# Two chained condition-plus-feed-forward blocks on one Trainium2 core: every engine's order written anew, GpSimd's bias addition moved, the weights' rounding and magnitudes divided between two engines

## The chip, the cores and the metric

The kernel runs on one core of a Trainium2 chip. The metric is the device time of one execution in microseconds (us). Before the change the median of three runs is 1074.61 us (1074.56 to 1075.24).

## The reference, cut to what matters

There are 64 batches of 64 rows by 512 columns, so 4096 rows of 512. Two blocks follow each other, each with a residual.

```python
def bitlinear158(x, w, b):                       # block 0
    xq = act_quant(rms_norm(x)); wq = weight_quant(w)
    return jnp.einsum('bsd,od->bso', xq, wq) + b
# weight_quant: scale = 1/mean(|w|); clip(round(w*scale), -1, 1)/scale  (one mean over the whole weight)
# act_quant: per row, scale = 127/max(|x|) (128 in block 1), round, clip
w0 = weights0[subject]; y = einsum('bct,bcd->bdt', x, w0) + bias[subject]
h = gelu(silu(bitlinear158(y, w1, b1)))          # 512 -> 2048
h = layer_norm(h, ln_g, ln_b)
x = x + bitlinear158(h, w2, b2)                  # 2048 -> 512
w0 = weights1[condition]; y = einsum('bct,bcd->bdt', x, w0)
g = silu(bitlinear(y, w_gate)) * bitlinear(y, w_up)      # 512 -> 2048 each
x = x + einsum(act_quant(fwht(g)), weight_quant(w_down)) # Walsh-Hadamard over 2048, then 2048 -> 512
```

## The kernel before

**Tiles and steps.** The rows are cut into 32 tiles of 128 rows (two batches). Five weights (W1, W2, GATE, UP, DOWN) are loaded, made ternary and turned on the chip first, each in four parts of 128x2048: a magnitude sum, the mean of the whole weight (`total_of` on TensorE, `mean_of` on VectorE), a rounding, a `clip`, eight transposes twice (`turn_weight`), and two copies out (`place`).

**What sets the order.** Each engine has one program, `step(u, i)`, a list of calls that is written out in the code and run for i = 0, 1, 2, ...; the middle steps are a hardware loop of two steps a round. In step i a call with `i - 5` works on tile i - 5. So the kernel is a software pipeline of about nine tiles deep, and each engine goes round the same cyclic list once per tile. Engines meet only at semaphores. `BANKS` says which values share each of TensorE's eight PSUM banks and in which order; a matmul waits until the value ahead of it in its bank has been read.

**One tile's way through the lists** (the number is the line of the kernel before):
- Block 0 input: `cond0` (TensorE L1372), `keep_x0`, `square_x0` (ScalarE L683, L689), `amax_x0` (VectorE L1004), `chain_x0` (GpSimd L476 to L500: six operations on 128x1 columns), `round_x0` (ScalarE L694), `turn_x0`, `take_x0` (L701), `up1` in four quarters (L1390), `scale_up1` (VectorE L1019).
- Hidden row: `silu_h`, `gelu_h`, `square_h` (ScalarE L706, L710, L717), `mean_h` and `rstd_h` (GpSimd L507; L515, L519), `centre` and `norm` (VectorE L1029, L1039: 128x2048, two inputs in SBUF each), `square_v` (ScalarE L723), `amax_v` (L1044), `chain_h` (GpSimd L527 to L551), `round_h` (ScalarE L728), `turn_h` (TensorE, two halves), `take_h` (ScalarE L735, two halves), `second` (L1455, four quarters). `residual_bias` (GpSimd L467, 128x512, two inputs in SBUF) adds b2 to the second copy of x, and `residual1` (VectorE L1055) adds that to the product.
- Block 1: `cond1` (L1407), `keep_x1` (ScalarE L742), `amax_x1` (VectorE L1060), `chain_x1` (GpSimd; parts 0 to 4 are L560, L564, L568, L575, L582; part 2 gives the factor that `round_x1` uses), `round_x1` (ScalarE L746), `turn_x1`, `take_x1` (VectorE L1067), `gate` and `up2` (L1390, four quarters each), `silu_gate` (ScalarE L757), `gate_up` (VectorE L1075), `turn_inter`, `take_inter` (L766), `had128` (L1443), `keep_low` (L787).
- Walsh-Hadamard and down: `butterfly1` (VectorE L1087, L1088), `butterfly2` to `butterfly4` (VectorE L999 addition and L1000 subtraction, 128x1024, two inputs in SBUF each), `amax_y` (L1105), `chain_out` (GpSimd L592 to L607), `round_y` (ScalarE L792), `turn_y`, `take_y` (L776), `down` (L1455; its first quarter has a small matmul, L1478, ahead), `residual2` (L1117), and the store.

**Weights before the change.** ScalarE takes parts 0, 1 and 2 of each weight's magnitudes (L660) and all 20 roundings (L665); VectorE takes the magnitudes of part 3 (L952).

Of the kernel before, what the change touches and what calls it, by code (L numbers as in the profile page):

```python
# [5 lines left out]
ALU = mybir.AluOpType  # L6
# [10 lines left out]
MAGIC = 1.5 * 2.0**23  # L17
# [6 lines left out]
def adaln_ffn_kernel(  # L24
# [34 lines left out]
    LOOP_FROM, LOOP_TO, LAST = 10, TILES, TILES + 8  # L59
# [22 lines left out]
    with ExitStack() as ctx:  # L82
# [70 lines left out]
        def c(name, par):  # L153
# [63 lines left out]
        w_abs = sem("w_abs")  # L217
        w_abs_last = sem("w_abs_last")
# [4 lines left out]
        w_rounded = sem("w_rounded")  # L223
# [62 lines left out]
        SLOT = [0, 1, 2, 1, 2]  # L286

# [23 lines left out]
        def _(sp):  # L311
# [1357 lines left out]
```

## Time and profile before

| | before |
|---|---|
| median of 3 runs | 1074.61 us |
| the profiled execution | 1075.66 us, of which its span is 1073.9 us |
| TensorE matmul busy | 939.6 us (87%) |
| TensorE weight loads busy (beside the matmuls) | 559.2 us (52%) |
| VectorE busy | 942.6 us (88%) |
| ScalarE busy | 934.9 us (87%) |
| GpSimd busy | 476.7 us (44%) |
| mean granted TensorE clock, share of full speed | 0.963 |
| moved to and from HBM | 51.79 MB in the data queue, 13.9% of 16 DMA engines' span |

Busy time is the time in which an engine had at least one instruction running. Waits, branches and DMA issues are not in it. Three engines lie within one per cent of each other, so the shares alone name no bound: which wait ends last is read from the chain, and separately for the filling stretch, the middle and the emptying one.

### The profile page before, as it was taken

How to read it: one execution, taken by the hardware profiler on the slowest of the kernel's cores; microseconds unless marked ns; L12 is line 12 of the kernel's file. 1: busy time of each engine (PE TensorE's matmuls, PEld its weight loads, DVE VectorE, ACT ScalarE, POOL GpSimd, SP SyncE). 2: the span in 40 equal slices, each digit the busy share in tenths (PEclk: the TensorE clock that was granted, in tenths of full speed). 3: DMA queues.
4: the chain of work that ended last, by engine and by line, in shares of the span. 5: the costliest groups of instructions: out<-in, count | busy, mean ns of one | idle time of the engine just before them, and what ended most of it. 6: DMA issues, size and time to landing. Idle time of an engine off the chain costs nothing.

```text
span 1073.9 us, 19675 instructions
## 1 busy us (share of the span) xinstructions
PE 939.6 (87%) x5886; PEld 559.2 (52%) x5886; DVE 942.6 (88%) x960; ACT 934.9 (87%) x1076; POOL 476.7 (44%) x814
## 2 busy tenths in 40 slices
PE   1553599999999999999999999999999999998973
PEld 1441355555555555555555555555555555555541
DVE  2885679999999999999999999999999999998654
ACT  6986889999999999999999999999999999998541
POOL 0023436454454555555545454545555555544110
PEclk9976799999999999999999999999999999999986
DMA  9672000111010001000000011100110100000000
GB/s 360 242 282 108 2 23 24 33 33 34 33 32 32 32 32 32 31 31 12 30 29 25 32 32 32 32 32 32 32 32 32 32 32 22 22 12 20 11 10 10
DMA packets 32490, 52.27 MB, mean 49 GB/s; under 512 B 12228, under 2 KB 12484, under 8 KB 31044
## 3 DMA queue, kind: packets, MB, share of 16 engines
q1 hardware_dynamic: 32452, 51.79, 13.9%
q8 instruction: 20, 0.33, 0.1%
q14 instruction: 18, 0.15, 0.0%
HBM read 43.39 MB, written 8.39 MB: 48 GB/s over the span
## 4 chain that ended last, share of the span: by engine, by line
ACT 33%; issue 24%; PE 18%; POOL 8%; DVE 7%; ACTq 1%; POOLq 0%; DVEq 0%
PE pB L1455 6%; ACT arena L706 5%; ACT scratch L717 5%; ACT arena L757 4%; PE pB L1443 4%; DVE arena L1039 4%; ACT L710 4%; ACT arena L792 4%; PE pB L1378 3%; POOL col L515 2%; ACT hq_t L735 2%; PE pB L1407 2%; PE pB L1390 2%; ACT xq_t L701 2%; ACT arena L710 1%
## 5 line engine op out<-in xcount | busy, mean ns | idle before, releaser
L1390 PE MATMUL pB<-gate_up_t,xq_t 128*128 128x512 bf16 x1024 | 233.0, 381 | 2.3 <-DVE xq_t L1067 1.9
L1390 PEld LDWEIGHTS pB<-gate_up_t,xq_t 128*128 128x128 bf16 x1024 | 100.0, 98 | 125.1 <-DVE xq_t L1067 3.3
L1378 PE MATMUL pB<-ident,arena 128*128 128x128 f16 (+1 forms) x1520 | 144.2, 238 | 23.6 <-ACT arena L792 23.6
L1378 PEld LDWEIGHTS pB<-ident,arena 128*128 128x128 f16 (+1 forms) x1520 | 122.2, 113 | 52.3 <-ACT arena L792 31.1
L1455 PE MATMUL pB<-w_t,hq_t 128*128 128x512 bf16 x512 | 132.4, 382 | 14.3 <-ACT hq_t L735 14.2
L1443 PEld LDWEIGHTS pB<-had,arena 128*128 128x128 f32 x1024 | 130.8, 194 | 24.9 <-issue 15.9
L1390 PE MATMUL pB<-w_t,xq_t 128*128 128x512 bf16 x512 | 132.0, 381 | 3.4 <-DVE down_t L1019 2.3
L1443 PE MATMUL pB<-had,arena 128*128 128x128 f32 x1024 | 131.1, 277 | 0.3 <-ACT low_half L787 0.3
L1455 PE MATMUL pB<-down_t,arena 128*128 128x512 bf16 x512 | 129.9, 388 | 0.0
L507 POOL TENSOR_SCALAR col<-col 128x1 f32<-128x1 f32 x32 | 32.6, 1020 | 206.0 <-ACT arena L710 197.3
L1039 DVE SCALAR_TENSOR_TENSOR arena<-arena,col,lnb_rows 128x2048 f32<-128x2048 f32 x31 | 103.7, 3346 | 19.6 <-POOL col L519 19.5
L999 DVE TENSOR_TENSOR arena<-arena 128x1024 f32<-128x1024 f32 x96 | 116.6, 1215 | 0.5
L1000 DVE TENSOR_TENSOR arena<-arena 128x1024 f32<-128x1024 f32 x96 | 116.3, 1212 | 0.0
L1019 DVE SCALAR_TENSOR_TENSOR arena<-pB,col,b_rows 128x512 f32<-128x512 f32 x124 | 91.6, 740 | 8.5 <-PE pB L1390 8.5
L728 ACT ACTIVATE arena<-arena,col 128x2048 f32<-128x2048 f32 x31 | 62.1, 2004 | 37.3 <-POOL col L544 37.3
L757 ACT ACTIVATE arena<-pB,col 128x512 f32<-128x512 f32 x128 | 81.5, 686 | 13.1 <-PE pB L1390 12.7
L1455 PEld LDWEIGHTS pB<-w_t,hq_t 128*128 128x128 bf16 x512 | 47.5, 98 | 72.2 <-ACT hq_t L735 19.9
L1075 DVE TENSOR_TENSOR arena<-arena,pB 128x512 f32<-128x512 f32 x128 | 81.5, 678 | 1.1 <-ACT arena L757 0.7
L776 ACT ACTIVATE arena<-pB,powers 128x1024 bf16<-128x1024 f16 x64 | 71.1, 1113 | 9.1 <-PE pB L1378 9.1
L792 ACT ACTIVATE arena<-arena,col 128x2048 f32<-128x2048 f32 x32 | 64.4, 2013 | 15.0 <-POOL col L600 14.8
L766 ACT ACTIVATE arena<-pB 128x512 f32<-128x512 f32 x128 | 72.7, 594 | 2.4 <-PE pB L1378 2.3
L1029 DVE SCALAR_TENSOR_TENSOR arena<-arena,col,g_rows 128x2048 f32<-128x2048 f32 x31 | 72.6, 2343 | 1.9 <-ACT scratch L717 1.9
(128 smaller groups left out, 1840.9 us busy)
## 6 DMA issues: line engine op xcount, KB each, us to landing
x<-in_x_dram SPq DMA_DIRECT2D x32, 256.0 KB, 2.8
xb<-in_x_dram SPq DMA_DIRECT2D x32, 256.0 KB, 2.8
out_dram<-arena SPq DMA_DIRECT2D x32, 256.0 KB, 2.0
gate_up_t<-in_L_ffn_w_dram SPq DMA_DIRECT2D x4, 1024.0 KB, 9.0
arena<-in_L_ffn_w_dram SPq DMA_DIRECT2D x4, 1024.0 KB, 13.9
arena<-in_L_ffn_w_gate_dram SPq DMA_DIRECT2D x4, 1024.0 KB, 19.7
arena<-in_L_ffn_w_up_dram SPq DMA_DIRECT2D x4, 1024.0 KB, 5.7
arena<-in_L_ffn_w_down_dram SPq DMA_DIRECT2D x4, 1024.0 KB, 6.8
```

What stands on the lines that cost most here:

```text
L757: nc.scalar.activation(inter[:, n * D:(n + 1) * D], bank("gate", n)[:, :], ACT.Silu, scale=c("dg", tile % 2)).then_inc(silu1_ready, 1)
L766: nc.scalar.activation(inter_t[:, 4 * n:4 * n + 4, :].rearrange("p h t -> p (h t)"), bank("inter", n)[:, :], ACT.Copy).then_inc(it_ready[n ...
L792: nc.scalar.activation(fly1, fly1, ACT.Copy, scale=c("yq", tile % 2), bias=MAGIC_LOW)\
L999: nc.vector.tensor_tensor(s, a, b, ALU.add).then_inc(fly_done, 1)
L1000: nc.vector.tensor_tensor(d, a, b, ALU.subtract).then_inc(fly_done, 1)
L1019: nc.vector.scalar_tensor_tensor(hid_of(u, tile)[:, cols], bank("up1", n)[:, :], c("d0", tile % 2), b1_rows[:, cols], ALU.mult, ALU.add).t ...
L1039: nc.vector.scalar_tensor_tensor(h, h, c("rstd", tile % 2), lnb_rows[:, :], ALU.mult, ALU.add)\
L1075: nc.vector.tensor_tensor(inter[:, cols], inter[:, cols], bank("up2", n)[:, :], ALU.mult)\
L1378: last = nc.tensor.transpose(dst[:, b * P:(b + 1) * P], src[:, (first + b) * P:(first + b + 1) * P], eye[:, :])
L1390: last = nc.tensor.matmul(dst[:, :], x_t[:, k, :], w_t[:, k, n * D:(n + 1) * D], start=(k == 0), stop=(k == KD - 1))
L1443: last = nc.tensor.matmul(bank("had", n)[:, b * P:(b + 1) * P], inter_t[:, 4 * n + b, :], had[:, :], start=(b == 0), stop=(b == 3), skip_g ...
L1455: last = nc.tensor.matmul(dst[:, :], x_t[:, k, :], w_t[:, k, :], start=(k == 0 and w_t is not down_t), stop=(k == KI - 1))
```

## The change

All five `step` lists and `BANKS` are replaced. The hardware loop starts at step 12 instead of 10, and one step is added at the end, since the store now stands first in the list of the DMA queue. The arithmetic on each value is the same, but for one thing: a rounding may now be done by VectorE instead of ScalarE.

```diff
-    LOOP_FROM, LOOP_TO, LAST = 10, TILES, TILES + 8
+    LOOP_FROM, LOOP_TO, LAST = 12, TILES, TILES + 9
...
-            (("total", 0, 0), ("weight", 30, 5), ("up1", 1, 4), ("weight", 9, 1), ("had", 2, 7), ("weight", 23, 2), ("weight", 36, 6), ("h", 1, 5)),
+            (("gate", 2, 7), ("weight", 15, 3), ("total", 0, 0), ("gate", 3, 7), ("weight", 27, 5), ("weight", 1, 0), ("weight", 35, 6), ("had", 0, 7), ("total", 3, 3), ("weight", 30, 5), ("sums", 0, 7), ("weight", 37, 6), ("weight", 12, 2)),
...
+        MAGNITUDES = {"act": ((W1, 1), (W1, 0), (W1, 3), (W1, 2), (W2, 0), (W2, 2), (W2, 1), (W2, 3), (GATE, 0), (GATE, 2), (GATE, 3), (UP, 1), (UP, 2), (UP, 3), (DOWN, 1), (DOWN, 0), (DOWN, 2), ),
+                      "dve": ((GATE, 1), (UP, 0), (DOWN, 3), ),}
+        ROUNDINGS = {"act": ((W1, 1), (W1, 3), (W2, 2), (W2, 0), (W2, 3), (GATE, 0), (GATE, 2), (GATE, 1), (GATE, 3), (UP, 0), (UP, 3), (DOWN, 3), (DOWN, 2), ),
+                     "dve": ((W1, 0), (W1, 2), (W2, 1), (UP, 1), (UP, 2), (DOWN, 0), (DOWN, 1), ),}
...
+            def round_weight(k, n):
+
+                dve.wait_ge(w_scaled, k + 1)
+                nc.vector.tensor_scalar(raw_part(k, n), raw_part(k, n), wcol[:, k, 2:3], MAGIC, ALU.mult, ALU.add)\
+                    .then_inc(w_rounded["dve"], 1)
...
-                dve.wait_ge(w_rounded, CHUNKS * k + n + 1)
+                for engine, parts in ROUNDINGS.items():
+                    if (k, n) in parts:
+                        dve.wait_ge(w_rounded[engine], issued(ROUNDINGS, engine, [(k, n)]))
...
-                if has(u, i - 3):
-                    chain_x0(u, i - 3, 1)
-                    chain_x0(u, i - 3, 2)
...
+                if has(u, i - 7):
+                    chain_x1(u, i - 7, 4)
+                if has(u, i - 5):
+                    residual_bias(u, i - 5)
```

ScalarE thus has 17 magnitude passes instead of 15 and 13 roundings instead of 20; VectorE has 3 magnitudes instead of 5 and 7 roundings instead of none.

**GpSimd, the bias addition, in an unrolled step.** `xb<-xb,b_rows` is `residual_bias`. Before, it stands behind `rstd_h` (L515, L519):

```order
L515 TENSOR_SCALAR col<-col 128x1
L519 TENSOR_TENSOR col<-col,powers 128x1
L467 TENSOR_TENSOR xb<-xb,b_rows 128x512
L607 TENSOR_SCALAR col<-col,wcol 128x1
L476 TENSOR_SCALAR col<-col 128x1
L527 TENSOR_SCALAR col<-col 128x1
```

After, it stands behind `chain_h` (L555 is its fifth operation) and ahead of `chain_x1` (parts 0, 1 and 2 are L571, L575 and L579; L511 is the sixth operation of `chain_x0`):

```order
L555 TENSOR_SCALAR col<-col 128x1
L593 TENSOR_SCALAR col<-col,wcol 128x1
L478 TENSOR_TENSOR xb<-xb,b_rows 128x512
L571 TENSOR_SCALAR col<-col 128x1
L575 TENSOR_TENSOR col<-col,powers 128x1
L511 TENSOR_SCALAR col<-col,wcol 128x1
L579 TENSOR_SCALAR col<-col 128x1
```

The bias addition has moved from the place ahead of VectorE's `norm` to the place behind the last operation that `round_h` waits for, and L511 now stands between parts 1 and 2 of `chain_x1`.

**ScalarE, from `square_v` to the next `silu_h`, in an unrolled step.** Before (L728 is `round_h`, L742 `keep_x1`, L735 `take_h`, L746 `round_x1`, L706 `silu_h`):

```order
L723 ACTIVATE scratch,col<-arena 128x2048
L787 ACTIVATE low_half<-pB 128x512
L766 ACTIVATE arena<-pB 128x512 x2
L728 ACTIVATE arena<-arena,col 128x2048
L742 ACTIVATE xc<-pB 128x512
L787 ACTIVATE low_half<-pB 128x512
L694 ACTIVATE xc<-xc,col 128x512
L735 ACTIVATE hq_t<-pB 128x1024
L701 ACTIVATE xq_t<-pB 128x512
L746 ACTIVATE xc<-xc,col 128x512
L706 ACTIVATE arena<-arena 128x2048
```

After (L742 is now `round_h`, L756 `keep_x1`, L708 `round_x0`, L749 `take_h`, L720 `silu_h`, L760 `round_x1`):

```order
L737 ACTIVATE scratch,col<-arena 128x2048
L780 ACTIVATE arena<-pB 128x512
L801 ACTIVATE low_half<-pB 128x512
L708 ACTIVATE xc<-xc,col 128x512
L780 ACTIVATE arena<-pB 128x512
L742 ACTIVATE arena<-arena,col 128x2048
L756 ACTIVATE xc<-pB 128x512
L801 ACTIVATE low_half<-pB 128x512
L715 ACTIVATE xq_t<-pB 128x512
L749 ACTIVATE hq_t<-pB 128x1024 x2
L720 ACTIVATE arena<-arena 128x2048
L760 ACTIVATE xc<-xc,col 128x512
```

`round_x0` has moved in front of `round_h`, both halves of `take_h` stand together in front of `silu_h`, and `round_x1` has moved behind `silu_h`.

**VectorE, around `amax_x1` (L1075 after), in an unrolled step after.** L1102 and L1103 are the two passes of `butterfly1`, L1014 and L1015 those of `butterfly2` and `butterfly3`, L1082 is `take_x1`:

```order
L1075 TENSOR_REDUCE col<-xc 128x1
L1102 TENSOR_TENSOR arena<-low_half,pB 128x512
L1103 TENSOR_TENSOR arena<-low_half,pB 128x512
L1014 TENSOR_TENSOR arena<-arena 128x2x512
L1015 TENSOR_TENSOR arena<-arena 128x2x512
L1014 TENSOR_TENSOR arena<-arena 128x4x256
L1015 TENSOR_TENSOR arena<-arena 128x4x256
L1082 TENSOR_SCALAR xq_t<-pB 128x512
```

Before, a `scale_up1` (L1019) stands between the second half of `butterfly1` and `butterfly2`, and `take_x1` between `butterfly2` and `butterfly3`; both have moved, so four two-input passes now follow each other.

On TensorE, from `turn_y` to `turn_h`, the list before is `turn_y` 0, `up1` 2, `turn_y` 1, `down` 0, `had128` 0, `down` 1, `turn_inter` 3, `down` 2 and 3, `had128` 1 and 2, `cond1`, `had128` 3, `turn_h` 0. After, it is `turn_y` 0 and 1, `up2` 3, `down` 0, `had128` 0, `down` 1, `up1` 3, `down` 2, `turn_inter` 3, `down` 3, `had128` 1 and 2, `cond1`, `turn_x0`, `had128` 3, `turn_h` 0 and 1.

## Rows read from the trace of the kernel before

**Rows 1.** By stretch: busy PE, PEld, DVE, ACT, POOL; granted clock; DMA share; GB/s.

```profile
0.00:83.30 83.30, 35.83 (x292) 27.27 (x293) 52.94 (x77) 65.46 (x56) 7.43 (x26) 0.90 0.80 297
83.30:196.90 113.60, 79.40 (x494) 45.81 (x492) 85.31 (x91) 93.79 (x103) 55.11 (x83) 0.85 0.10 33
196.90:940.10 743.20, 721.30 (x4499) 425.63 (x4497) 711.55 (x703) 699.15 (x834) 380.56 (x650) 1.00 0.09 30
```

**Rows 2.** Timeline of ScalarE, `silu_h` of tiles 4 and 31: start, length.

```profile
196.91 1.92 ACT L706 ACTIVATE arena<-arena 128x2048 f32<-128x2048 f32 x1
...
967.93 1.90 ACT L706 ACTIVATE arena<-arena 128x2048 f32<-128x2048 f32 x1
```

**Rows 3.** The chain that ended last, through two tiles: start, length, piece.

```profile
596.91 1.72 ACT arena L706
...
611.30 0.62 PE pB L1378 x8
...
620.30 1.11 PE pB L1407 x2
...
625.27 1.72 ACT arena L706
...
653.88 1.72 ACT arena L706
```

**Rows 4.** Timeline of all engines around `centre`, `norm` and `residual_bias`.

```profile
608.94 2.35 DVE L1029 SCALAR_TENSOR_TENSOR arena<-arena,col,g_rows 128x2048 f32<-128x2048 f32 x1
...
611.67 1.27 POOL L467 TENSOR_TENSOR xb<-xb,b_rows 128x512 f32<-128x512 f32 x1
...
611.73 3.35 DVE L1039 SCALAR_TENSOR_TENSOR arena<-arena,col,lnb_rows 128x2048 f32<-128x2048 f32 x1 [0.44 <-POOL col L519]
```

**Rows 5.** Waits from 196.9 to 940.1 us: total, times, longest.

```profile
ACT arena L728 <- POOL col L544: 32.1, 26, 1.5
...
ACT arena L776 <- PE pB L1378: 6.8, 26, 0.3
```

**Rows 6.** Timeline of TensorE, the parts that the new order joins.

```profile
605.30 3.62 PE L1390 MATMUL pB<-gate_up_t,xq_t 128*128 128x512 bf16 x16
...
621.24 1.05 PE L1443 MATMUL pB<-had,arena 128*128 128x128 f32 x8
622.13 0.61 PE L1378 MATMUL pB<-ident,arena 128*128 128x128 f16 x8
```

**Rows 7.** Timeline of all engines while emptying: `amax_x1`, `butterfly2`, parts 2 and 3 of `chain_x1`.

```profile
994.08 0.69 DVE L1060 TENSOR_REDUCE col<-xc 128x1 f32<-128x512 f32 x1 [0.42 <-ACT xc L742]
...
996.03 0.19 POOL L568 TENSOR_SCALAR col<-col 128x1 f32<-128x1 f32 x1 [0.20 <-POOL col L564]
...
996.06 1.23 DVE L999 TENSOR_TENSOR arena<-arena 128x1024 f32<-128x1024 f32 x1
...
996.20 2.28 POOL L575 TENSOR_SCALAR col<-col,wcol 128x1 f32<-128x1 f32 x1
```

**Rows 8.** Timeline of all engines while filling: part 3 of `chain_x1` and `butterfly2`.

```profile
167.76 2.83 POOL L575 TENSOR_SCALAR col<-col,wcol 128x1 f32<-128x1 f32 x1
...
168.11 1.20 DVE L999 TENSOR_TENSOR arena<-arena 128x1024 f32<-128x1024 f32 x1
```

**Rows 9.** ScalarE's groups from 0 to 83.3 us: count, busy, mean ns, idle before.

```profile
L665 ACT ACTIVATE arena<-arena,wcol 128x2048 f32<-128x2048 f32 x12 | 23.4, 1988 | 1.4 <-DVE wcol L963 1.4
L660 ACT ACTIVATE low_half<-arena 128x2048 bf16<-128x2048 f32 x8 | 15.2, 1898 | 2.8 <-DMA arena<-in_L_ffn_w_up_dram 2.4 <-ACT low_half L660 0.4
L665 ACT ACTIVATE gate_up_t<-gate_up_t,wcol 128x2048 f32<-128x2048 f32 x4 | 7.7, 1992 | 0.3 <-DVE wcol L963 0.3
```

**Rows 10.** VectorE's clip of a weight part, the whole program.

```profile
L969 DVE TENSOR_SCALAR arena<-arena 128x2048 f16<-128x2048 f32 x16 | 19.3, 1217 | 2.0 <-ACT arena L665 2.0
```

**Rows 11.** ScalarE's `silu_gate` and `take_y`, the whole program.

```profile
L757 ACT ACTIVATE arena<-pB,col 128x512 f32<-128x512 f32 x128 | 81.5, 686 | 13.1 <-PE pB L1390 12.7
L776 ACT ACTIVATE arena<-pB,powers 128x1024 bf16<-128x1024 f16 x64 | 71.1, 1113 | 9.1 <-PE pB L1378 9.1
```

More of the change, by code:

```diff
@@ new lines, in step @@
+                if has(u, i - 5):
+                    silu_h(u, i - 5)
+                if has(u, i - 7):
+                    round_x1(u, i - 7)
+                if has(u, i - 5):
+                    gelu_h(u, i - 5)
+                if first(u, i - 2):
+                    magnitude(GATE, 2)
+                if has(u, i - 7):
+                    silu_gate(u, i - 7, 0)
+                if first(u, i - 1):
+                    round_weight(W1, 3)
+                if first(u, i - 4):
+                    round_weight(UP, 0)
@@ L857, in step @@
                 if has(u, i - 8):
-                    round_y(u, i - 8)
+                    take_y(u, i - 8, 1)
+                if first(u, i - 3):
+                    magnitude(UP, 2)
+                if has(u, i - 7):
+                    take_inter(u, i - 7, 1)
+                if first(u, i - 6):
+                    round_weight(DOWN, 2)
+                if has(u, i - 5):
+                    square_v(u, i - 5)
+                if first(u, i - 1):
+                    magnitude(W2, 1)
@@ L1207, in step @@
+                if first(u, i - 3):
+                    place(W2, 3, 1)
+                if first(u, i - 2):
+                    place(W2, 2, 0)
+                if first(u, i - 3):
+                    place(GATE, 0, 0)
+                    place(GATE, 0, 1)
+                if has(u, i - 4):
+                    scale_up1(u, i - 4, 1)
                 if has(u, i - 7):
@@ L1219, in step @@
                     gate_up(u, i - 7, 2)
+                if first(u, i - 1):
+                    place(W1, 2, 1)
+                if first(u, i):
+                    clip(W1, 1)
+                if has(u, i - 5):
+                    centre(u, i - 5)
+                if first(u, i - 1):
+                    place(W1, 3, 0)
+                if has(u, i - 5):
+                    norm(u, i - 5)
                 if has(u, i - 3):
                     amax_x0(u, i - 3)
-                if has(u, i - 5):
-                    centre(u, i - 5)
@@ L1261, in step @@
+                if first(u, i - 1):
+                    place(W1, 3, 1)
                 if first(u, i - 5):
```

806 lines of the change are left out of this document (385 added, 421 removed).

## The prediction

> **What bounds the kernel now.** I read the views from coarse to fine. The busy time by stretch [rows 1] says that the program has three parts. Up to 83.3 us, when `silu_h` of tile 0 starts, ScalarE is busy 65.5 us, VectorE 52.9 and TensorE 35.8; from there to 196.9 us (`silu_h` of tile 4) the pipeline fills; then it runs level at full granted clock, and in the 743.2 us up to 940.1 TensorE is busy 97%, VectorE 96% and ScalarE 94%. The reader should see that no engine is full there, although all three are nearly so: something goes round between them.
>
> The starts of `silu_h` [rows 2] give the period. From tile 4 to tile 31 they lie 771.02 us apart, 27 periods of 28.56 us. Behind the last one come 106.0 us to the end of the span at 1073.9.
>
> The chain of waits [rows 3] shows what the period is made of. The two `silu_h` at 596.91 and 625.27 are 28.36 us apart. In between, ScalarE alone carries the chain until `round_y` ends and the transposes of `turn_y` start at 611.30 (14.39 us); then TensorE carries it to the end of `cond1`, 620.30 + 1.11 = 621.41 (10.11 us); then ScalarE again from `keep_x1` to the next `silu_h` (3.86 us). The next tile takes 28.61 us (to 653.88) and goes another way: through `square_h`, `rstd_h`, `norm`, `square_v`, `chain_h` and `round_h`. So two rings of almost equal length bound the kernel, and the new order has to shorten both.
>
> The second ring contains a collision. `centre` and `norm` do the same kind of work on 128x2048, but `centre` takes 2.35 us and `norm` 3.35 [rows 4]. `residual_bias` started 0.06 us ahead of that `norm` and took 1.27 us. The two engines exclude each other there, which costs VectorE 1.00 us a tile.
>
> The page "SBUF — State Buffer" of the Trainium skill, section "SBUF: two separate sides", says that VectorE operations with two SBUF inputs and GpSimd operations share a port pair under an exclusive lock for a whole instruction. By that rule `norm` would be late by 1.27 - 0.06 = 1.21 us; the trace has 1.00.
>
> **The change, part by part.**
>
> *The bias addition.* It now follows the last operation of `chain_h`, when `round_h` starts. By VectorE's new order it runs beside `residual1`, `scale_up1` and the first half of `butterfly1`, which read PSUM, and not beside `norm`. VectorE's busy time per tile falls by 1.0 us, from 27.3 (711.55 us over 743.2, times 28.56) to 26.3. `residual1` needs the sum only a step later. If it slipped onto `butterfly2`, the 1.0 us would come back there.
>
> *The second ring.* `gate_up` 2 now stands ahead of `centre`. After `square_h` come two quarters of `silu_gate`, `gate_up` 2, `centre` and `norm`, 1.2 + 0.8 + 2.35 + 0.3 + 2.35 = 7.0 us. ScalarE meanwhile has three quarters of `silu_gate` at 0.69 and two `take_y` at 1.11 [rows 11], `round_y` at about 2.0 like every 128x2048 pass, `keep_x0`, two `take_inter` and `square_x0` at about 0.6 each, some 8.7 us with the short wait for `take_y`. The ring through `norm` no longer closes first; with 3.35 in place of 2.35 it would come within 0.7 us of it. What remains of it is ScalarE's wait for `chain_h` ahead of `round_h`, 32.1 us in 26 tiles, 1.23 each [rows 5]. There, 0.6 us of `round_x0` now stands in front of `round_h`, so 0.6 is left. ScalarE's sum per tile: busy 26.9 (699.15 / 743.2 x 28.56), 0.26 for `take_y` (6.8 us in 26), 0.6: 27.8 us.
>
> *The first ring.* From `silu_h` to the end of `round_y` half a `take_h` and a quarter of `silu_gate` leave, `round_x1` enters: 14.39 less some 1.0, i.e. 13.4. Then TensorE: to the end of `cond1` the list is that of before with one product of four matmuls more (16 take 3.62 us [rows 6], so 0.9), 11.0 us at most; the 10.11 hold about 0.5 us of gaps, so 10.5 at least. But the ring now returns through `turn_h` instead of `cond1`: `turn_x0` 0.2, `had128` 3 0.9 and `turn_h` 0 0.6 [rows 6], and 0.2 to hand over. Then both `take_h`, 2.0 us. Sum 13.4 + (10.5 to 11.0) + 1.9 + 2.0 = 27.8 to 28.3. I take the lower end, since `turn_y` stands in one piece now and `up2` 3, `up1` 3 have their inputs long before.
>
> *The third ring.* `amax_x1` is followed on VectorE by `butterfly1`, 2, 3, `take_x1`, 4, `scale_up1`, `amax_y`, then GpSimd's `chain_out`, then `round_y`: by their durations 14.9 us from `keep_x1`, then 1.9 for `round_y`, 10.5 to 11.0 to the end of `cond1`, 0.3: 27.6 to 28.1. It is as long as the others.
>
> So the period is **27.8 us**, bounds 27.2 (ScalarE's 26.9 and one small wait) and 28.4. Over 27 periods the gain is 27 x 0.76 = 20.5 us.
>
> *The weights.* Up to `silu_h` of tile 0 ScalarE has 16 roundings and 14 magnitudes before [rows 9] (two groups of three magnitudes are not shown); after, by its list, 11 and 14. Five roundings at 1.99 us start to end, 1.9 start to start, are 9.5 us. The price on VectorE is not in the trace: 128x2048 float32 to float32, one input. It lies between the `clip` of 1.22 us [rows 10] and the two-input `centre` of 2.35; I take 1.22, the nearer form. Four of them (W1 0 and 2, W2 1, UP 1) come by then, 4.9 to 9.4 us, against two magnitudes fewer; VectorE is idle 30 of these 83.3 us, so they lie beside ScalarE. ScalarE's idle 17.8 us (83.3 - 65.5) I set at 12 to 18: the waits for loads and scales stay (2.8 and 1.7 us in [rows 9]), and the first pass now waits for the second part of W1. So `silu_h` of tile 0 starts at 56.0 + 12 to 18 = 68 to 74; I take 71, a gain of 12.3 us.
>
> *Filling.* From there to tile 4 it was 113.6 us with ScalarE busy 93.8. The count of weight passes left on ScalarE is the same (five), now three magnitudes and two roundings. Four collisions of 1.0 go, and `clip` no longer stands between `centre` and `norm`; the bounds are 4 and 14 us of gain, I take 9.
>
> *Emptying.* The lists hold the same work, ring by ring: 106.0 us, within 2.
>
> **Sum.** 71 + (113.6 - 9) = 175.6; 27 x 27.8 = 750.6; 106.0: span 1032.2 us, against 1073.9. The profiled execution took 1075.66 us, the median of the runs 1074.61, 0.7 above the span; so **1033 us**.
>
> **Rivals.**
>
> *A, slower: the factor of `round_x1` starves behind the butterflies.* Part 2 of `chain_x1` now comes behind another small operation and just as `butterfly2` starts. In the emptying stretch `butterfly2` followed `butterfly1` directly, as it now always does: it started 1.98 us after `amax_x1` [rows 7], part 2 at 1.95 us came through, and part 3 right behind it took 2.28 us, over both passes [rows 7]; in another place the same operation took 2.83 [rows 8]. After the change the place of the first is taken by L511 and that of the held one by part 2: it would end 1.98 + 2.4 = 4.4 us after `amax_x1`, and `round_x1`, 4.6 us of ScalarE's work later, would just not wait. That is my main case. If L511 itself is held over both passes, part 2 is held over `butterfly3` too and ends 2.4 us later: the period is about 29.9 us, 175.6 + 27 x 29.9 + 106.7 = 1090 us. It decides from a wait of 1.5 us per tile (27 x 1.5 = 41). For it: the one of 2.83 us had begun 0.35 us ahead of the pass that held it [rows 8]. Against it: the one at 1.95 us came through with 0.03 us to spare [rows 7], and L511 would have 0.2.
>
> *B, half of that.* The same in one of the loop's two steps, or the bias addition slipping onto `butterfly2`: period 28.9 and 28.8, 1063 us.
>
> *C, the steady part gains nothing:* a bank or a hand-over not seen here closes a ring at 28.5 us; only the filling gains: 1052 us.
>
> *D, better:* all rings come out at ScalarE's busy time, 27.0 us, and the filling as far as I can count it (167 us to tile 4): 1003 us.
>
> **How the numbers follow.** Main case 0.62, with its own range 1012 to 1050 (period 27.2 to 28.3, tile 4 at 168 to 186 us). A 0.12, B 0.12, C 0.08, D 0.04, anything else that ends at no gain or slower 0.02. The range that leaves out A, D and the last, 0.18 in all, is 1010 to 1066. The three runs before lie within 0.06%; 0.2%, 2.1 us, is about what a measurement of this kernel can tell from no change. Faster: main, B, C and D, 0.86; slower: A and half of the last, 0.13; the same: 0.01.
>
> **What would show it.** `norm` at 2.35 us beside `centre`, and `residual_bias` still near 1.3 us. Starts of `silu_h` 27.8 us apart, the first near 71 us, that of tile 4 near 176. ScalarE's wait ahead of `round_h` near 0.6 us a tile. `round_x1` without a wait: if ScalarE waits there for part 2 of `chain_x1` (L579) for more than a few tenths, and that operation or L511 shows 2 us or more across a butterfly, A or B holds. VectorE's rounding at 1.2 us. I am wrong if the chain goes through another engine than ScalarE and TensorE in the middle stretch, or if tile 0 is not reached by 75 us.

## The result, and the profile after

The changed kernel takes 1044.35 us (median of 4 runs, 1042.43 to 1045.14), the kernel before in the same comparison 1074.92 us (1074.56 to 1076.51). The ratio is 0.971, 95% interval 0.9693 to 0.9727: 30.6 us faster. The forecast was 1033 us in a range of 1010 to 1066. The profiled execution took 1045.14 us, of which its span is 1043.3.

By stretch, cut at `silu_h` of tiles 0, 4 and 31 (busy PE, PEld, DVE, ACT, POOL; granted clock; DMA share; GB/s), against [rows 1]:

```profile
0.00:73.60 73.60, 31.45 (x249) 23.42 (x250) 47.65 (x71) 55.77 (x51) 7.46 (x26) 0.86 0.88 331
73.60:181.04 107.44, 84.41 (x532) 50.01 (x542) 91.02 (x103) 94.27 (x105) 41.83 (x81) 0.87 0.12 38
181.04:939.29 758.25, 738.63 (x4584) 433.82 (x4664) 716.19 (x729) 727.64 (x861) 365.70 (x669) 1.00 0.10 30
939.29:1043.30 104.01, 72.16 (x428) 42.58 (x432) 65.49 (x66) 50.51 (x60) 24.99 (x40) 0.86 0.03 12
```

The starts of `silu_h` (now L720) cut the time into the four terms of the forecast's sum:

| us | before | forecast | after | gain forecast | gain measured |
|---|---|---|---|---|---|
| to `silu_h` of tile 0 | 83.3 | 71 | 73.6 | 12.3 | 9.7 |
| tile 0 to tile 4 | 113.6 | 104.6 | 107.4 | 9.0 | 6.2 |
| 27 periods, tile 4 to 31 | 771.0 | 750.6 | 758.25 | 20.5 | 12.8 |
| the rest | 106.0 | 106.0 | 104.0 | 0 | 2.0 |

So the period is 758.25 / 27 = 28.08 us, where the forecast had 27.8 and [rows 2] had 28.56. Of the 11.1 us by which the span was missed, the period makes 7.6, the filling 2.8, the start 2.6 and the emptying -2.0.

The first ring of the forecast, for one tile (timelines of ScalarE and TensorE: `silu_h`, `round_y` L806, `cond1` L1429, `take_h` L749, the next `silu_h`):

```profile
602.77 1.91 ACT L720 ACTIVATE arena<-arena 128x2048 f32<-128x2048 f32 x1
...
614.33 2.01 ACT L806 ACTIVATE arena<-arena,col 128x2048 f32<-128x2048 f32 x1
...
626.27 1.10 PE L1429 MATMUL pB<-x,cw 128*128 128x512 f32 x2
...
629.10 1.94 ACT L749 ACTIVATE hq_t<-pB 128x1024 bf16<-128x1024 f16 x2
630.92 1.92 ACT L720 ACTIVATE arena<-arena 128x2048 f32<-128x2048 f32 x1
```

`centre` (L1044), `norm` (L1054) and the bias addition (L478) in the same place of the loop, from the timeline of all engines (start, length), against [rows 4]:

```profile
614.52 2.34 DVE L1044 SCALAR_TENSOR_TENSOR arena<-arena,col,g_rows 128x2048 f32<-128x2048 f32 x1
616.97 2.35 DVE L1054 SCALAR_TENSOR_TENSOR arena<-arena,col,lnb_rows 128x2048 f32<-128x2048 f32 x1
...
625.77 1.29 POOL L478 TENSOR_TENSOR xb<-xb,b_rows 128x512 f32<-128x512 f32 x1
```

The collision is gone and the addition costs what it did. Two waits of ScalarE are left in the middle (total, times, longest), against [rows 5]: ahead of `round_h` (L742) for `chain_h`, 0.60 us a tile, as forecast, and ahead of `take_y` (L790) for TensorE's transposes (L1400), 0.26:

```profile
ACT arena L742 <- POOL col L555: 15.6, 26, 0.6
...
ACT arena L790 <- PE pB L1400: 6.7, 26, 0.3
```

The factor of `round_x1` (L760) comes through (GpSimd, L511 and parts 2 and 3 of `chain_x1`, L579 and L586):

```profile
629.86 0.27 POOL L511 TENSOR_SCALAR col<-col,wcol 128x1 f32<-128x1 f32 x1
630.09 1.21 POOL L579 TENSOR_SCALAR col<-col 128x1 f32<-128x1 f32 x1
631.27 1.24 POOL L586 TENSOR_SCALAR col<-col,wcol 128x1 f32<-128x1 f32 x1
...
632.72 0.72 ACT L760 ACTIVATE xc<-xc,col 128x512 f32<-128x512 f32 x1
```

L511 starts 0.16 us ahead of `butterfly2` (630.02) and passes; part 2 is held over one pass and ends at 631.30. ScalarE's `round_x1` starts 1.80 us after `silu_h` does, at 632.72 for this tile: 1.4 us to spare, no wait.

VectorE's rounding (L965) is the one new kind of work, 1.28 us where 1.22 was taken. Up to 73.6 us it has two groups, five roundings together, where the forecast counted four:

```profile
L965 DVE TENSOR_SCALAR arena<-arena,wcol 128x2048 f32<-128x2048 f32 x3 | 3.8, 1277 | 0.0
L965 DVE TENSOR_SCALAR gate_up_t<-gate_up_t,wcol 128x2048 f32<-128x2048 f32 x2 | 2.6, 1282 | 0.0
```

### The profile page after: what moved, and what is told of

It is laid out like the page before. It is cut to its first block and busy times, and to the rows that moved or that the text cites. A ratio compares the mean times of both kernels' runs of the same rounds, so it can differ in the third digit from the quotient of the medians.

```text
span 1043.3 us, 19418 instructions
## 1 busy us (share of the span) xinstructions
PE 926.6 (89%) x5789; PEld 549.8 (53%) x5886; DVE 920.3 (88%) x965; ACT 928.2 (89%) x1073; POOL 440.0 (42%) x814
## 5 line engine op out<-in xcount | busy, mean ns | idle before, releaser
L1412 PE MATMUL pB<-gate_up_t,xq_t 128*128 128x512 bf16 x991 | 236.1, 382 | 9.4 <-DVE xq_t L1082 6.6
L1400 PE MATMUL pB<-ident,arena 128*128 128x128 f16 (+1 forms) x1520 | 130.0, 239 | 16.6 <-ACT arena L806 15.7
L1400 PEld LDWEIGHTS pB<-ident,arena 128*128 128x128 f16 (+1 forms) x1520 | 120.4, 113 | 32.4 <-ACT arena L806 16.1
L1465 PE MATMUL pB<-had,arena 128*128 128x128 f32 x1024 | 132.3, 277 | 0.2 <-ACT arena L771 0.2
L1465 PEld LDWEIGHTS pB<-had,arena 128*128 128x128 f32 x1024 | 124.7, 192 | 14.3 <-ACT arena L771 5.0
L1477 PE MATMUL pB<-down_t,arena 128*128 128x512 bf16 x483 | 126.7, 385 | 1.8 <-issue 0.3
L1477 PE MATMUL pB<-w_t,hq_t 128*128 128x512 bf16 x481 | 119.9, 380 | 4.6 <-ACT hq_t L749 2.7
L1014 DVE TENSOR_TENSOR arena<-arena 128x1024 f32<-128x1024 f32 x96 | 117.3, 1222 | 3.1
L1015 DVE TENSOR_TENSOR arena<-arena 128x1024 f32<-128x1024 f32 x96 | 116.6, 1215 | 0.0
L771 ACT ACTIVATE arena<-pB,col 128x512 f32<-128x512 f32 x128 | 84.0, 681 | 15.5 <-PE pB L1412 15.1
L1412 PEld LDWEIGHTS pB<-w_t,xq_t 128*128 128x128 bf16 x512 | 47.9, 99 | 86.3 <-ACT arena L771 26.0
L487 POOL TENSOR_SCALAR col<-col 128x1 f32<-128x1 f32 x32 | 14.4, 449 | 185.6 <-ACT scratch L703 185.6
L780 ACT ACTIVATE arena<-pB 128x512 f32<-128x512 f32 x128 | 77.7, 609 | 5.4 <-PE pB L1400 5.4
L742 ACT ACTIVATE arena<-arena,col 128x2048 f32<-128x2048 f32 x31 | 62.1, 2003 | 20.8 <-POOL col L555 20.8
L790 ACT ACTIVATE arena<-pB,powers 128x1024 bf16<-128x1024 f16 x64 | 71.1, 1113 | 10.1 <-PE pB L1400 10.1
L806 ACT ACTIVATE arena<-arena,col 128x2048 f32<-128x2048 f32 x32 | 64.4, 2011 | 16.0 <-POOL col L611 15.9
L1054 DVE SCALAR_TENSOR_TENSOR arena<-arena,col,lnb_rows 128x2048 f32<-128x2048 f32 x31 | 72.9, 2351 | 3.2
```

The costliest lines, as they stand in the source:

```text
L771: nc.scalar.activation(inter[:, n * D:(n + 1) * D], bank("gate", n)[:, :], ACT.Silu, scale=c("dg", tile % 2)).then_inc(silu1_ready, 1)
L780: nc.scalar.activation(inter_t[:, 4 * n:4 * n + 4, :].rearrange("p h t -> p (h t)"), bank("inter", n)[:, :], ACT.Copy).then_inc(it_ready[n ...
L790: nc.scalar.activation(hq1_t[:, 8 * n:8 * n + 8, :].rearrange("p k t -> p (k t)"), bank("y", n)[:, :].bitcast(F16), ACT.Relu, scale=-1.0, ...
L1014: nc.vector.tensor_tensor(s, a, b, ALU.add).then_inc(fly_done, 1)
L1015: nc.vector.tensor_tensor(d, a, b, ALU.subtract).then_inc(fly_done, 1)
L1054: nc.vector.scalar_tensor_tensor(h, h, c("rstd", tile % 2), lnb_rows[:, :], ALU.mult, ALU.add)\
```

## Experiments

Each was timed in three rounds beside the kernel before. The columns are the times at which `silu_h` starts in the profiled execution, the period from tile 4 to tile 31, and the median:

| kernel | tile 0 | tile 4 | tile 31 | period | median us |
|---|---|---|---|---|---|
| before | 83.31 | 196.91 | 967.93 | 28.56 | 1074.9 |
| after | 73.60 | 181.04 | 939.29 | 28.08 | 1044.35 |
| e1 before, bias addition moved | 84.57 | 195.20 | 959.80 | 28.32 | 1064.85 |
| e2 after, bias addition back | 72.67 | 183.07 | 941.03 | 28.07 | 1047.32 |
| e3 after, roundings on ScalarE | 76.14 | 192.12 | 950.04 | 28.07 | 1057.84 |
| e4 `square_v` early | 71.56 | 178.64 | 936.90 | 28.08 | 1043.25 |
| e5 `silu_gate` 1 early | 71.37 | 178.39 | 936.36 | 28.07 | 1044.0 |
| e6 both | 72.81 | 180.82 | 938.92 | 28.08 | 1044.46 |
| e7 and `round_y` early | 72.11 | 180.40 | 964.47 | 29.04 | 1070.59 |
| e8 one operation ahead of part 2 | 72.06 | 179.54 | 937.84 | 28.09 | 1043.39 |
| e9 e4, a `had128` behind `cond1` | 73.03 | 182.28 | 970.97 | 29.21 | 1079.53 |
| e10 e9, W1's start as before | 71.62 | 180.51 | 967.42 | 29.15 | 1077.93 |
| e11 after, `turn_x0` ahead of `cond1` | 73.08 | 180.53 | 934.79 | 27.94 | 1040.35 |
| e12 two operations ahead of part 2 | 70.93 | 178.45 | 992.78 | 30.16 | 1100.94 |

The start varies between runs of one and the same list: the ten kernels that begin as the changed one does (all but before, e1, e3 and e10) reach tile 0 at 70.9 to 73.6 us. The period is steadier: the changed kernel, e2 to e6 and e8, all with different lists, lie between 28.07 and 28.09 us, so it tells more than the medians.

### The bias addition alone, in both orders (e1, e2)

```diff
 # e1, GpSimd
                 if has(u, i - 5):
                     mean_h(u, i - 5)
+                    residual_bias(u, i - 5)
...
                     rstd_h(u, i - 5, 1)
-                    residual_bias(u, i - 5)
```

> The kernel before, with only the bias addition moved: from behind rstd_h to behind mean_h, where VectorE runs amax_y. Theory (the collision costs VectorE 1.00 us a tile, but a second ring of 28.36 us lies just under the one of 28.61): norm falls from 3.35 to 2.35 us, the period only from 28.56 to about 28.3 to 28.4, so 27 x 0.2 = 5 us in the middle and up to 4 us while filling: 1065 us (1062 to 1070). Rival (the collision is what sets the period): 27 x 1.0 + 4 = 31 us less, 1044 us. Second rival (GpSimd's addition costs VectorE as much beside amax_y): amax_y longer by about 1 us, 1072 to 1078 us.

Ratio to before 0.9897 (0.9881 to 0.9914), 1064.85 us. In the groups of VectorE (count, busy, mean ns, idle before) `norm` is at its short length, and `amax_y`, which the addition now runs beside, is not longer than the 2.3 us that such a reduction takes elsewhere:

```profile
L1105 DVE TENSOR_REDUCE col<-arena 128x1 f32<-128x2048 f32 x32 | 73.2, 2286 | 1.1
L1039 DVE SCALAR_TENSOR_TENSOR arena<-arena,col,lnb_rows 128x2048 f32<-128x2048 f32 x31 | 73.0, 2354 | 20.5 <-POOL col L519 20.4
...
L1044 DVE TENSOR_REDUCE col<-arena 128x1 f32<-128x2048 f32 x31 | 70.5, 2274 | 0.0
```

VectorE is freed of 1.00 us a tile, the period gains only 0.24 (28.56 to 28.32): it falls to the length of the first ring of [rows 3], 28.36 us. The chain of e1 goes through that ring in one tile (`turn_y` at 606.51 to the end of `cond1` at 616.63) and in the next through `square_v` and `chain_h`, no longer through `norm`.

```diff
 # e2, GpSimd
                     rstd_h(u, i - 5, 1)
+                    residual_bias(u, i - 5)
...
                     chain_x1(u, i - 7, 4)
-                if has(u, i - 5):
-                    residual_bias(u, i - 5)
```

> The changed kernel, with only the bias addition put back behind rstd_h. Theory (after the change ScalarE's own list sets the period of 28.08 us, and square_v starts 1.5 us after norm has ended): norm takes 3.35 us again, VectorE's busy time rises by 1.0 us a tile, the period stays at 28.1, filling loses up to 4 us: 1044 to 1048 us. Rival (the moved addition is where the gain comes from): 27 x 1.0 + 4 = 31 us more, 1075 us.

1047.32 us, ratio 0.973 (0.9714 to 0.9747), the period unchanged at 28.07; filling takes 110.4 us instead of 107.4. So the moved addition is worth 3.0 us in the new order by the medians. By stretch it is 3.0 while filling, where e1 has the same (113.6 to 110.6), and some 2 while emptying: behind tile 31 come 106.1 us in e2 against 104.0, and in e1 103.6 against 106.0 (the other lists with a period of 28.07 to 28.09 lie between 103.7 and 105.0). (In the profiled executions tile 0 came 0.9 us earlier in e2, so that the spans differ by 3.8.)

In the middle the new order hides the collision. It comes in two forms, in tiles that follow each other (timeline of VectorE and GpSimd; L1043 is `centre` here, L1053 `norm`):

```profile
616.31 1.28 POOL L478 TENSOR_TENSOR xb<-xb,b_rows 128x512 f32<-128x512 f32 x1
616.32 3.42 DVE L1043 SCALAR_TENSOR_TENSOR arena<-arena,col,g_rows 128x2048 f32<-128x2048 f32 x1
619.84 2.35 DVE L1053 SCALAR_TENSOR_TENSOR arena<-arena,col,lnb_rows 128x2048 f32<-128x2048 f32 x1
...
644.38 2.35 DVE L1043 SCALAR_TENSOR_TENSOR arena<-arena,col,g_rows 128x2048 f32<-128x2048 f32 x1
644.51 3.35 POOL L478 TENSOR_TENSOR xb<-xb,b_rows 128x512 f32<-128x512 f32 x1
646.84 3.18 DVE L1053 SCALAR_TENSOR_TENSOR arena<-arena,col,lnb_rows 128x2048 f32<-128x2048 f32 x1
```

When the addition starts 0.01 us ahead, `centre` takes 1.07 us more; when it starts 0.13 us behind, it is held until `centre` is through and then costs `norm` 0.83.

The page "SBUF — State Buffer" of the Trainium skill, section "SBUF: two separate sides", says that whichever of the two starts first keeps the shared ports for its whole instruction, and names VectorE operations with two SBUF inputs. These rows agree in the order of events. By that rule `centre` would lose 1.27 us in the first form, and `norm` in the second the 1.02 for which the addition still runs when `norm` starts (646.84 to 647.86). The losses are 1.07 and 0.83, 0.2 less in both, as in [rows 4] (1.00 where 1.21 would follow).

`amax_y`, with one input, is not held in e1.

### The roundings (e3)

```diff
-        ROUNDINGS = {"act": ((W1, 1), (W1, 3), (W2, 2), (W2, 0), (W2, 3), ...
-                     "dve": ((W1, 0), (W1, 2), (W2, 1), (UP, 1), (UP, 2), (DOWN, 0), (DOWN, 1), ),}
+        ROUNDINGS = {"act": ((W1, 0), (W1, 1), (W1, 2), (W1, 3), (W2, 2), (W2, 1), (W2, 0), (W2, 3), ...
+                     "dve": ()}
```

> The changed kernel, with the seven roundings of VectorE given back to ScalarE, the orders otherwise as changed. Theory (up to silu_h of tile 0 ScalarE's list sets the end): four roundings at 1.9 us come by then, so tile 0 at 73.6 + 7.6 = 81 us, and three more while filling, of which a part falls into waits: 1052 to 1058 us. Rival (loads set the start; the 17.8 us in which ScalarE is idle take the roundings in): tile 0 at 74 to 76 us, 1045 to 1048 us.

1057.84 us, ratio 0.9836 (0.9819 to 0.9852). The sum is the theory's, the place is not: tile 0 comes 2.5 us later, filling takes 8.5 us more (116.0 against 107.4). Five roundings stood ahead of tile 0, not the four that were expected. ScalarE is busy 64.9 us there instead of 55.8, 9.1 more, and its waits took in 6.6 of it, as the rival had it; the filling paid instead. Of its 8.5 us, 8.2 lie between tiles 1 and 2 (25.3 to 33.4): two more roundings stand on ScalarE there (3.8 us), a `clip` that VectorE has ahead of `centre` waits for them, and ScalarE's wait for `norm` grows from 0.68 to 5.08 us.

### What closes the loop at 28.08 us (e4 to e7, e9, e11)

```diff
 # e4, ScalarE
+                if has(u, i - 5):
+                    square_v(u, i - 5)
                 if has(u, i - 7):
                     take_inter(u, i - 7, 1)
-                if has(u, i - 5):
-                    square_v(u, i - 5)
```

> The changed kernel, with ScalarE's square_v moved ahead of the second take_inter, so that chain_h starts 0.5 us earlier. Theory (the period of 28.08 us is ScalarE's own: 26.95 busy, 0.60 ahead of round_h, 0.26 ahead of take_y, 0.27 between instructions): the wait ahead of round_h falls to about 0.1, the period to 27.6, 27 x 0.5 = 13 us: 1031 us (1029 to 1036). Rival (the rings through TensorE, 27.3 us busy a tile, or through VectorE are as long and take over): the wait turns up elsewhere on ScalarE, the period stays at 28.0 to 28.1: 1042 to 1045 us.

1043.25 us, the period 28.08 as before the edit: the rival. ScalarE's wait ahead of `round_h` went and came back one instruction later, ahead of `keep_x1`, for TensorE's `cond1` (L1429):

```profile
ACT xc L756 <- PE pB L1429: 13.4, 26, 0.9
```

So ScalarE's own list was not the bound. The chain that ended last now runs through TensorE's stretch from `up1` 2 to `cond1` and back through ScalarE; ahead of it stands the wait for the bank that `up1` 2 shares with `gate` 1.

```diff
 # e5 (alone) and e6 (with e4), ScalarE
+                if has(u, i - 7):
+                    silu_gate(u, i - 7, 1)
                 if has(u, i - 5):
                     square_h(u, i - 5)
-                if has(u, i - 7):
-                    silu_gate(u, i - 7, 1)
```

> The changed kernel, with ScalarE's silu_gate 1 moved ahead of square_h. The PSUM bank that up1 2 writes is the one that gate 1 was in, so TensorE's up1 2 waits 0.45 us a tile for silu_gate 1. Theory (two rings of 28.05 us bind at once: ScalarE's own through chain_h, and cond1 - keep_x1 - silu_gate 1 - up1 2 - cond1 through this bank): the wait of up1 2 goes, ScalarE's 0.60 us ahead of round_h stays, the period stays at 28.05: 1042 to 1046 us. Rival (TensorE alone binds, ScalarE's wait follows from it): the period falls to 27.6 to 27.9, 1032 to 1040 us.

> The edits of the last two kernels together: square_v ahead of the second take_inter, and silu_gate 1 ahead of square_h; each alone leaves the period at 28.05. Theory (two rings bind at once): with both shortened the period falls to that of the next ring, round_y - turn_y - cond1 - keep_x1 - round_y, 16.9 us on ScalarE and 10.8 to 11.0 on TensorE, 27.75 to 27.9 us: 27 x 0.2 = 5 us less, 1037 to 1041 us. Rival (TensorE's 27.3 us of work with small gaps is the bound): 28.0, 1042 to 1045 us.

1044.0 and 1044.46 us, periods 28.07 and 28.08. In e5 the wait of `up1` 2 falls from 11.2 us in 26 tiles to 2.3, in e6 ScalarE's ahead of `round_h` is gone as well, and the period doesn't move, together or apart, so "two rings bind at once" falls too. In e6 the chain shows what is left (start, length, piece; L806 is `round_y`, L1400 the transposes, L1429 `cond1`):

```profile
614.31 1.90 ACT arena L806
616.21 0.05 issue
616.26 1.07 PE pB L1400 x16
...
626.18 1.04 PE pB L1429 x2
...
628.40 0.91 PE pB L1400 x16
...
629.88 1.02 ACT hq_t L749
630.90 1.80 ACT arena L720
```

`round_y` to `turn_y`, TensorE with hardly a gap to the end of `cond1` (616.26 to 627.22, 10.96 us) and on to `turn_h`, then `take_h` and `silu_h`: this is the first ring of the forecast.

```diff
 # e7, on top of e6, ScalarE
-                if has(u, i - 3):
-                    keep_x0(u, i - 3)
                 if has(u, i - 8):
                     round_y(u, i - 8)
+                if has(u, i - 3):
+                    keep_x0(u, i - 3)
```

> The last kernel, with round_y also moved ahead of keep_x0 on ScalarE, so that turn_y comes 0.6 us earlier and take_y waits behind one pass more. Theory (the third ring in line is the one through round_y and turn_y): the period falls to 27.5 to 27.65, ScalarE's 26.95 busy, 0.27 between instructions and up to 0.4 of waits: 1031 to 1036 us. Rival (another ring, that of amax_y and chain_out on the way to round_y, has no 0.5 us to give): ScalarE waits ahead of round_y, the period of the last kernel stays.

1070.59 us, period 29.04: neither. `keep_x0` (L697) empties the bank that `turn_inter` 1 writes next, and TensorE now waits for it:

```profile
PE pB L1400 <- ACT xc L697: 28.5, 26, 1.3
```

It tells nothing on the ring, but prices a bank: two passes of ScalarE changed places, and 1 us a tile is lost.

```diff
 # e9, on top of e4, TensorE
                     had128(u, i - 7, 1)
-                    had128(u, i - 7, 2)
                 if has(u, i - 6):
                     cond1(u, i - 6)
+                if has(u, i - 7):
+                    had128(u, i - 7, 2)
```

> The kernel with square_v early, and on TensorE the third product of had128 (0.9 us) moved from in front of cond1 to behind it. Theory (after square_v's move two rings still bind at 28.05 us, both on TensorE's stretch that ends with cond1: from up1 2, and from turn_y; the stretch from turn_y to the end of cond1 is 11.0 us of work without gaps, not 10.5): the stretch loses 0.9 us, up to 0.2 of which a wait of cond1 for residual2's bank may take back, ScalarE's wait ahead of keep_x1 (0.46) goes, and the period falls to 27.6 to 27.8, 27 x 0.35 = 9 us: 1033 to 1038 us. Rival (TensorE's whole list of 27.3 us with its gaps binds): 1041 to 1045 us. Second rival (butterfly1, which now waits for that product, makes amax_y late and round_y wait): 1044 to 1055 us.

1079.53 us, period 29.21, above every expectation. `cond1` did not come earlier, since it waits for `residual1`, which VectorE can do only behind `residual2` (which reads the buffer of x that `residual1` writes next), which needs the last `down`. Behind `cond1` the product that was moved (L1465) now stands ahead of `turn_h`, so that ScalarE waits for `turn_h` ahead of `take_h` (L749), 0.8 us a tile, which lies on the first ring; and VectorE's `butterfly1` (L1102) waits for the product too:

```profile
DVE arena L1102 <- PE pB L1465: 36.2, 23, 1.6
...
ACT hq_t L749 <- PE pB L1400: 20.7, 26, 0.8
...
PE pB L1429 <- DVE x L1070: 22.8, 25, 1.3
```

So of the 1.13 us by which the period grew, some 0.8 are the product's new place on the ring. And the two products that stood ahead of `cond1` had nearly covered the 1.75 us from the last `down` through VectorE to `cond1`.

```diff
 # e11, the changed kernel, TensorE
+                if has(u, i - 3):
+                    turn_x0(u, i - 3)
                 if has(u, i - 6):
                     cond1(u, i - 6)
-                if has(u, i - 3):
-                    turn_x0(u, i - 3)
```

> The changed kernel, with TensorE's turn_x0 (four transposes, 0.22 us) moved from behind cond1 to in front of it. Theory (TensorE's stretch from turn_y to the end of cond1, 11.0 us of work without gaps, is part of a ring that binds at 28.05 us with no slack): the period rises by about 0.2 us, 27 x 0.2 = 6 us: 1048 to 1052 us. Rival (only ScalarE's ring through chain_h binds in the changed kernel, and TensorE has slack in front of cond1): no change, 1042 to 1045 us.

1040.35 us (1039.3 to 1041.87), ratio 0.9678 (0.9661 to 0.9696), period 27.94: faster, which neither had. The theory was that 0.22 us more ahead of `cond1` costs 0.22. But that place had a small hole, the wait for `residual1` (which e9 had shown): `cond1` starts 9.93 us behind the end of `round_y` in the changed kernel (616.34 to 626.27) and 10.04 in e11, so `turn_x0` fell half into the hole, and `turn_h` (L1400, x16), which no longer has `turn_x0` between itself and `cond1`, starts 12.03 and 11.84 us behind that end:

```profile
628.37 1.06 PE L1400 MATMUL pB<-ident,arena 128*128 128x128 f16 x16
```

```profile
611.44 2.02 ACT L806 ACTIVATE arena<-arena,col 128x2048 f32<-128x2048 f32 x1
...
623.50 1.08 PE L1429 MATMUL pB<-x,cw 128*128 128x512 f32 x2
...
625.30 1.06 PE L1400 MATMUL pB<-ident,arena 128*128 128x128 f16 x16
```

On ScalarE `take_h` (L749) follows `take_x0` (L715) after 0.65 us in the changed kernel and after 0.48 in e11:

```profile
628.45 0.60 ACT L715 ACTIVATE xq_t<-pB 128x512 bf16<-128x512 f16 x1
629.10 1.94 ACT L749 ACTIVATE hq_t<-pB 128x1024 bf16<-128x1024 f16 x2
```

```profile
625.66 0.60 ACT L715 ACTIVATE xq_t<-pB 128x512 bf16<-128x512 f16 x1
626.14 1.96 ACT L749 ACTIVATE hq_t<-pB 128x1024 bf16<-128x1024 f16 x2
```

The 0.17 us is too short for the list of waits, but it is the place where the ring closes: taking it away moved the period by 0.15, where taking away 0.60 (e4) and 0.45 us (e5) elsewhere moved nothing. Over 27 periods that is 4.0 us, as much as the medians differ. The four runs of e11 (1039.3 to 1041.87) all lie below the four of the changed kernel (1042.43 to 1045.14).

### The slower rival (e8, e12)

```diff
 # e8, GpSimd; e12 also puts part 3 ahead of part 2, and round_x1 waits for both
+                if has(u, i - 6):
+                    chain_h(u, i - 6, 5)
                 if has(u, i - 7):
                     chain_x1(u, i - 7, 2)
                     chain_x1(u, i - 7, 3)
-                if has(u, i - 6):
-                    chain_h(u, i - 6, 5)
```

> The changed kernel, with GpSimd's sixth operation of chain_h (L562) moved ahead of part 2 of chain_x1, so that two small operations stand between parts 1 and 2. Tests the slower rival of the forecast. Theory (which operation is held, and over how many passes, goes by its place against butterfly2, 3 and 4): L562 then takes 1.2 us, part 2 1.24 and part 3 2.34; part 2 ends 1.2 us later than now, round_x1 has 1.5 us to spare and does not wait: 1042 to 1046 us. Rival (L562 is held over both passes wherever it stands): part 2 ends 3.6 us later, round_x1 waits 2.1 us, period 30, 1095 us.

> The changed kernel, with L562 and part 3 of chain_x1 both moved ahead of part 2, the factor of round_x1. Prices the slower rival of the forecast. Theory (an operation on GpSimd that meets butterfly2 or butterfly3 is held for one pass or for both, 1.2 or 2.3 us): L562 takes 2.3 us, part 3 another 2.3, part 2 slips through between or behind, and ends 2.2 us after round_x1 could start; the period rises to 30 to 30.5 us and the time to 1097 to 1112 us. Worse (part 2 is held over butterfly4 as well): period 32.5 us, 1165 us. Rival (a held operation costs ScalarE nothing, since round_x1 has other work around it): 1042 to 1046 us.

e8: 1043.39 us, no change. The time is the theory's, the holds are not: L562 is held over both passes, as the rival had it, and part 2 then slips through between `butterfly2` and `butterfly3`, ending 0.13 us ahead of `round_x1` (631.25):

```profile
628.62 2.34 POOL L562 TENSOR_SCALAR col<-col,wcol 128x1 f32<-128x1 f32 x1
630.93 0.19 POOL L579 TENSOR_SCALAR col<-col 128x1 f32<-128x1 f32 x1
```

e12: 1100.94 us, ratio 1.0246 (1.0225 to 1.0266). Behind L562 (2.36 us) and part 3 (1.30, where 2.3 was expected), part 2 takes 1.17, and ScalarE waits for it ahead of `round_x1`:

```profile
ACT xc L760 <- POOL col L579: 45.1, 25, 2.1
```

So the rival's mechanism is real and its price as worked out (period 29.9 and 1090 us forecast for a late factor; 30.16 and 1101 here). It did not strike, by 1.4 us a tile.

### The start (e10)

The magnitudes of W1 as before the change: parts 0 to 2 on ScalarE, part 3 on VectorE.

```diff
-        MAGNITUDES = {"act": ((W1, 1), (W1, 0), (W1, 3), (W1, 2), (W2, 0), ...
-                      "dve": ((GATE, 1), (UP, 0), (DOWN, 3), ),}
+        MAGNITUDES = {"act": ((W1, 0), (W1, 1), (W1, 2), (W2, 0), ...
+                      "dve": ((W1, 3), (GATE, 1), (UP, 0), (DOWN, 3), ),}
```

> The last kernel, with the magnitudes of W1 as before the change: parts 0, 1, 2 on ScalarE, part 3 on VectorE, which is idle then. Theory (ScalarE's idle time at the start is the wait of 7.0 us for the second part of W1 and one of 2.1 us): its first pass starts near 6.2 instead of 9.0 us and one pass of 1.9 us leaves, so silu_h of tile 0 comes 2 to 4 us earlier than 72 us, and the time falls by as much. Rival (the loads of the weights that follow set tile 0): ScalarE waits for W2 or UP instead, tile 0 at 71 to 73 us, no change against the last kernel.

1077.93 us against 1079.53 for e9. The first pass starts at 6.26 instead of 8.93 us, yet the first rounding only at 19.84 instead of 20.62: ScalarE waits for loads 9.5 us up to there (4.26, 0.68, 1.19 and 3.36) instead of 9.0 (6.93 and 2.10), so the earlier start only spreads the same wait. Tile 0 is at 71.62, inside the spread of 70.9 to 73.6: what the order is worth stays open.

## Why the prediction was right, and where it missed

- **The collision.** Right: `norm` at 2.35, the addition at 1.29, VectorE's busy time 716.19 / 27 = 26.5 us a tile (26.3 forecast). The forecast did not price what the move alone is worth; e2 does: 3 us, in the filling and the emptying, and none in the middle.
- **The second ring.** Right: it no longer closes first. Even with the collision (e2) the period stays.
- **The first ring.** The step that failed is the term of TensorE between `turn_y` and the end of `cond1`: the forecast bounded it by 10.5 and 11.0 us and took "the lower end". Measured from the silu_h at 602.77: 13.57 to the end of `round_y` (13.4 forecast), 11.03 to the end of `cond1`, 1.73 to `take_h` (1.9), 1.82 for both `take_h` (2.0); together 28.15. With 11.0 in place of 10.5 the forecast's own sum would have been 28.3. Of the 0.5 us that it called gaps in the 10.11 of [rows 3], nothing was gained: the stretch is work but for the hole of some 0.1 us ahead of `cond1` that e11 found, with two products covering VectorE's `residual2` and `residual1` there (e9). The term was 0.5 too short and the other three together 0.2 too long; the period came out 0.28 longer, 7.6 us over 27 of them.
- **What shortened the period.** Piece by piece, [rows 3] had 14.39, 10.11 and 3.86 us, and the new ring has 13.57, 11.03 and 3.55: the extra product on TensorE took back what ScalarE's new order gave, and the way back from `cond1` to `silu_h` is shorter. The period fell by 0.48 us. The moved addition alone gives 0.24 of it in the old order (e1). The new lists and `BANKS` give all of it without the moved addition (e2), and also without the divided roundings (e3). Which step of a list does it was not tried.
- **ScalarE's sum.** Its terms hold, 26.95 busy, 0.60 and 0.26 of waits, 27.81; but it was no period: the same sum for the kernel before, 26.9 + 1.23 + 0.26 = 28.4, already fell 0.2 short of 28.56, in pieces too short for the list of waits.
- **The third ring.** It has room: GpSimd's `chain_out` ended 0.69 us before `round_y` started (613.64, 614.33).
- **The weights.** ScalarE's busy time up to tile 0 came out as counted (55.8 us, 56.0 forecast). Its idle time was set at 15 us of 12 to 18 and stayed at 17.8, as before: the first pass waits 7.0 us for its part of W1 where it waited 4.2, and all waits for loads up to there are 11.0 us where they were 12.0. The profiled execution is also the latest of the ten with this start, which reach tile 0 from 70.9 us on, so part of these 2.6 us is chance.
- **Filling.** 6.2 us of gain in the bounds of 4 to 14, 9 taken. Collisions gave 3.0 where 4 were counted; the remaining 5 were a guess and came to 3.2. The roundings act here more than at the start (e3), which the forecast, counting passes, had not seen. Why tile 3 still comes 29.47 us after tile 2 was not tried.
- **Emptying.** 2.0 us shorter than said, at the edge of its bounds. The forecast took no collision out of it, yet the moved addition is worth about as much there in both orders (e1, e2). Only one `norm`, 1.0 us, meets the addition in that stretch before the change, so half of the 2.0 is unexplained.
- **The chain.** The forecast said it is wrong if the chain leaves ScalarE and TensorE in the middle. The chain of the changed kernel is followed back only to 959 us; those of e4 and e6 in the middle are of ScalarE and TensorE alone.
- **Rivals.** A, slower, is real (e12) and was 1.4 us a tile away, where the forecast thought `round_x1` would "just not wait": its main case had part 2 held over both passes, and in this loop it is held over one. C's way (a bank nobody had looked at) was found twice, in `up1` 2, which does not bind, and in e7, where it costs 1 us a tile. The main case's own range, 1012 to 1050, is narrower than its two bounds give together: 168 + 27 x 27.2 + 106.7 is 1009, 186 + 27 x 28.3 + 106.7 is 1057. The result lies in both.

## What to carry to other kernels

When several rings of a software pipeline lie within a few tenths of each other, removing a visible wait moves it one instruction on; the ring that binds may show only a wait of 0.17 us, so add up each ring piece by piece and take gaps out of it only where the trace shows them. A collision that costs an engine 1 us a tile is worth that only if the engine is on the ring: here it gave 0.24 us in the old order and nothing in the new. Before two instructions change places, look up which buffer or PSUM bank each of them sets free and who writes it next.

## What the runs showed of the hardware

A small GpSimd operation that meets VectorE's two-input passes is held for one pass (1.2 us) or for both (2.3), and it is not the order alone that decides: part 3 took 1.24 us in the changed kernel and 2.28 in e8, both times right behind part 2, and L562 2.34 in both. The place against the pair of passes goes with it. In the changed kernel's loop part 3 starts 0.10 us behind the second pass of a butterfly and takes 1.24, L562 0.07 behind a first pass and takes 2.34. In most of its steps outside the loop part 2 comes through at 0.19, part 3 starts 0.13 behind a first pass and takes 2.29, and L562 starts 0.01 ahead of one and takes 1.30:

```profile
854.74 0.19 POOL L579 TENSOR_SCALAR col<-col 128x1 f32<-128x1 f32 x1
854.90 2.29 POOL L586 TENSOR_SCALAR col<-col,wcol 128x1 f32<-128x1 f32 x1
857.16 1.30 POOL L562 TENSOR_SCALAR col<-col,wcol 128x1 f32<-128x1 f32 x1
```

Part 2, which reads one column where L562 and part 3 read two, is let go after one pass even behind a first one (0.06 us behind it, 1.21). Why stays open.

VectorE rounds 128x2048 float32 in 1.28 us where ScalarE takes 1.99.
